# Three spills and six loads a tile for the stacked attention operands, with parts as views and idle matmuls in the last end

**Trace summary.** How to read it: one execution, slowest core, us unless ns; L and a number is a source line. 1 busy time by engine, 2 the same in 40 slices (tenths; PEclk the granted TensorE clock), 3 DMA queues, 4 the chain that set the end, 5 groups by cost and what they waited for, 6 DMA issues and landing times.

```text
span 118.1 us, 3834 instructions; the slowest of 8 cores (115.2 to 118.1 us)
## 1 busy us (share of the span) xinstructions
PE 99.0 (84%) x1195; PEld 66.3 (56%) x1195; DVE 71.8 (61%) x206; ACT 72.6 (62%) x189; POOL 44.4 (38%) x108
## 2 busy tenths in 40 slices
PE   4999949789899699898598879999979999969431
PEld 1556506375657387475366447666646666759220
DVE  4593798996537427851574677798847996110311
ACT  1322597689862635436359666846788989995230
POOL 7700050259632733645323784327032432224000
PEclk9999999999999958999999999999999999999965
DMA  1837998600000000226242124302600000000000
GB/s 38 204 101 169 215 174 162 103 24 0 6 3 6 0 0 14 52 76 136 64 133 75 33 57 126 88 18 62 160 27 6 0 28 6 0 0 6 22 0 22
DMA packets 6815, 7.13 MB, mean 60 GB/s; under 512 B 3851, under 2 KB 5259, under 8 KB 6796
## 3 DMA queue, kind: packets, MB, share of 16 engines
q1 hardware_dynamic: 6506, 6.64, 23.8%
q10 hardware_dynamic: 290, 0.24, 1.0%
HBM read 4.53 MB, written 1.05 MB: 47 GB/s over the span
## 4 chain that ended last, share of the span: by engine, by line
PE 58%; issue 12%; DVE 8%; ACT 7%; DMA 7%; SPq 2%; POOL 2%; DVEq 1%; ACTq 0%; POOLq 0%
PE ps L1180 9%; PE ps L1163 8%; PE ps L1132 6%; PE ps L879 5%; PE ps L1128 5%; DMA qs<-scratch 4%; DMA scratch<-parts 3%; ACT probs_ring L836 2%; PE ps L1091 2%; PE ps L961 2%; PE ps L1093 1%; POOL rstd L582 1%; PE ps L1198 1%; ACT squares L695 1%; PE ps L1204 1%
## 5 line engine op out<-in xcount | busy, mean ns | idle before, releaser
L1519 DVE TENSOR_REDUCE mrow<-ps 128x1 f32<-128x384 f32 (+3 forms) x44 | 26.0, 636 | 7.1 <-PE ps L1132 7.0
L836 ACT ACTIVATE probs_ring<-ps 128x512 f32<-128x512 f32 (+1 forms) x44 | 22.7, 561 | 2.8 <-PE ps L1163 2.6
L1163 PE MATMUL ps<-qs,ks 128*128 128x128 bf16 x160 | 15.0, 219 | 1.9 <-ACT probs_ring L836 1.6
L663 POOL TENSOR_SCALAR_AFFINE_SELECT probs_ring<-probs_ring 128x512 f32<-128x512 f32 x16 | 10.2, 644 | 15.1 <-ACT probs_ring L836 14.9
L1132 PE MATMUL ps<-ks,qs 128*128 128x128 bf16 (+3 forms) x64 | 15.4, 298 | 0.0
L1163 PEld LDWEIGHTS ps<-qs,ks 128*128 128x128 bf16 x160 | 10.7, 97 | 5.9 <-issue 4.9
L1128 PE MATMUL ps<-cbf 128*128 128x128 bf16 (+2 forms) x44 | 10.7, 243 | 2.8 <-DMA qs<-scratch 1.5
L1180 PE MATMUL ps<-probs_ring,va 128*32 128x128 f32 x320 | 11.3, 276 | 0.1
L879 PE MATMUL ps<-heat 128*128 128x512 bf16 x24 | 9.1, 503 | 1.5 <-POOL heat L533 1.5
L824 ACT ACTIVATE qs<-ps 32x512 bf16<-32x512 f32 x16 | 9.0, 586 | 2.0 <-PE ps L1142 1.8
L1180 PEld LDWEIGHTS ps<-probs_ring,va 128*32 128x32 f32 x320 | 8.1, 109 | 1.9 <-issue 1.3
(11 more groups left out here) (207 smaller groups left out, 209.3 us busy)
## 6 DMA issues: line engine op xcount, KB each, us to landing
ks<-scratch SPq DMA_DIRECT2D x12, 96.0 KB
qs<-scratch SPq DMA_DIRECT2D x4, 288.0 KB
qs<-zeros SPq DMA_DIRECT2D x1, 896.0 KB
scratch<-parts SPq DMA_DIRECT2D x24, 32.0 KB, 1.6
cs<-rope SPq DMA_DIRECT2D x2, 256.0 KB
ks<-head_rows SPq DMA_DIRECT2D x1, 512.0 KB
w<-weights SPq DMA_DIRECT2D x1, 384.0 KB, 3.1
ks<-zeros SPq DMA_DIRECT2D x1, 384.0 KB
```

What stands on the lines that cost most here:

```text
L663: pool.affine_select(diagonal, diagonal, [[0, 4], [1, P]], ALU.is_ge, 0.0, base=0, channel_multiplier=-1).then_inc(causal_ready, 1)
L836: act.activation(probs(c, n * m, m), ps[:, score_bank(c, n), 0:m * (c + 1) * P].rearrange("p (m n) -> p m n", m=m), ACT.Exp, scale=SCALE). ...
L1163: mm = pe.matmul(o[:, i, kt, :], ks[:, kt, h, :], qs[:, c, h, :], start=(i == 0 and kt == 0), stop=True, skip_group_check=True)
L1519: dve.tensor_reduce(mrow[:, c, h:h + m], ps[:, bank, 0:m * width].rearrange("p (m k) -> p m k", m=m), AX.X, ALU.max).then_inc(max_done, 1)
```

**Timings so far.**

| what | value |
|---|---|
| median of 3 runs | 120.29 us (119.31 to 121.3) |
| the profiled execution | 119.66 us |
| span of its slowest core | 118.1 us |
| TensorE matmuls, busy | 99.0 us, 84% |
| VectorE, ScalarE, GpSimd busy | 71.8, 72.6, 44.4 us |
| packets of all DMA queues | 6815, of which 3851 under 512 B |
| spills `scratch<-parts` | 24 of 32 KB |
| loads `ks<-scratch`, `qs<-scratch` | 12 of 96 KB, 4 of 288 KB |

**Reference program.**

```python
# x: (8, 512, 128)
def _L0_attn_a_ref(x, ...):     # gated linear attention, 8 heads of 16, then LayerNorm
    ...
def _L0_attn_b_ref(x, qkv_w, qkv_b, proj_w, proj_b):
    qkv = x @ qkv_w.T + qkv_b
    ...                          # 16 heads of 8
    q = q * cos + _rotate_half(q) * sin
    k = k * cos + _rotate_half(k) * sin
    scores = jnp.einsum('bhsd,bhtd->bhst', q, k) * scale
    ...                          # causal mask
    probs = jax.nn.softmax(scores, axis=-1)
    ctx = jnp.einsum('bhst,bhtd->bhsd', probs, v)
    ...
    return out @ proj_w.T + proj_b

def _L0_ffn_ref(x, weight):
    return jnp.einsum('bsi,oi->bso', x, jnp.sign(weight))

x = x + _L0_attn_a_ref(_layernorm(x), ...)
x = x + _L0_ffn_ref(_layernorm(x), L0_ffn_weight)
x = x + _L0_attn_b_ref(_layernorm(x), ...)
x = x + _L0_ffn_ref(_layernorm(x), L0_ffn_weight)
```

**Patch.** Queries and keys of a part are spilled in one transfer, so that a tile has three spills in place of six. Queries are loaded in three transfers with an outermost dimension of eight, one for each of the three rows that hold the same query part, in place of one with an outermost dimension of 24; the rows of `ks` and `qs` hold the same parts as before. The first two parts are now the upper 16 bits of the f32 words, read as a strided bf16 view, in place of rounded values. For all four tiles ScalarE copies them out, and VectorE forms both residues; before, VectorE did all of it for tiles 0 and 3, and ScalarE with GpSimd for tiles 1 and 2. In the last tile's end VectorE copies the transposed `xk` in place of ScalarE, and TensorE runs nine matmuls on a tile of zeros, between the steps of the chain. The four order strings are rearranged.

```diff
-        q_parts = scratch[:, 0].rearrange("c (d n) (h t) -> c d n h t", n=PARTS, h=HA)
-        k_parts = scratch[:, 1].rearrange("c (n d) (h t) -> c d n h t", n=PARTS, h=HA)
+        by_row = scratch.rearrange("c k (n r) (h t) -> c k n (r h) t", n=PARTS, t=P)
...
+        def upper(ap):
+            return ap.bitcast(BF16).rearrange("p n (t k) -> p n t k", k=2)[:, :, :, 1]
+        def rest(c):
+            return roped_qk[:, c % 2, :, 0, :]
...
                 for n in range(PARTS):
-                    sp.wait_ge(part_ready[c], n + 1)
-                    sp.dma_start(k_parts[c, :, n], parts[:, c, n, 1, :]).then_inc(k_spilled[n], 16)
-                    sp.dma_start(q_parts[c, :, n], parts[:, c, n, 0, :]).then_inc(q_spilled[c], 16)
+                    if n < 2:
+                        sp.wait_ge(part_ready[c], n + 1)
+                    else:
+                        sp.wait_ge(res_ready[c], 2)
+                    sp.dma_start(by_row[c, :, n].rearrange("k r t -> r k t"), parts[:, c, n, :, :]).then_inc(spilled[n], 16)
 
                 def key_part(m):
-                    sp.wait_ge(k_spilled[m], 16 * (c + 1))
+                    sp.wait_ge(spilled[m], 16 * (c + 1))
                     sp.dma_start(ks[m:K_USED:PARTS, c, :, :].rearrange("p h t -> p (h t)"),
-                                 k_parts[c, :, m].rearrange("d h t -> d (h t)").unsqueeze(1)
+                                 scratch[c, 1, m * DA:(m + 1) * DA, :].unsqueeze(1)
                                  .broadcast_to([DA, PARTS, HA * P])).then_inc(stacked[c], 16)
 
                 for m in range(PARTS):
                     key_part(m)
-                sp.wait_ge(q_spilled[c], PARTS * 16)
-                sp.dma_start(qs[0:K_USED, c, :, :].rearrange("p h t -> p (h t)"),
-                             q_parts[c].rearrange("d n h t -> (d n) (h t)").unsqueeze(1)
-                             .broadcast_to([DA * PARTS, PARTS, HA * P])).then_inc(stacked[c], 16)
+                for m in range(PARTS):
+                    sp.dma_start(qs[m:K_USED:PARTS, c, :, :].rearrange("p h t -> p (h t)"),
+                                 scratch[c, 0].rearrange("(n d) x -> d n x", n=PARTS)).then_inc(stacked[c], 16)
...
-                for n in range(2 if residues_aside(c) else 0):
-                    yield
-                    pool.wait_ge(part_ready[c], n + 1)
-                    residue(pool, c, n)
...
-                if residues_aside(c):
...
+                act.activation(parts[:, c, 0, :, :], upper(qkf[:, c, :, :]), ACT.Copy).then_inc(part_ready[c], 1)
+                yield
+                act.wait_ge(res_ready[c], 1)
+                act.activation(parts[:, c, 1, :, :], upper(rest(c)), ACT.Copy).then_inc(part_ready[c], 1)
...
-                if not residues_aside(c):
...
+                dve.tensor_tensor(rest(c), qkf[:, c, :, :], upper(qkf[:, c, :, :]), ALU.subtract).then_inc(res_ready[c], 1)
+                yield
+                dve.wait_ge(res_ready[c], 1)
+                dve.tensor_tensor(parts[:, c, 2, :, :], rest(c), upper(rest(c)), ALU.subtract).then_inc(res_ready[c], 1)
...
+            def warm(c, n):
+                for _ in range(n if c == LAST else 0):
+                    pe.matmul(ps[:, BK_E[0], :], heat[:, 0:P], heat[:, :], start=True, stop=True)
...
             def end(c):
                 yield
+                if c == LAST:
+                    pe.wait_ge(max_done, maxima_before(C - 1, 1) + MAX_GROUPS[C - 1])
+                warm(c, 1)
                 pe.wait_ge(ot_ready, c + 1)
...
+                warm(c, 2)
                 pe.wait_ge(ctx_ready, c + 1)
...
+                warm(c, 2)
                 pe.wait_ge(ct_ready, c + 1)
...
+                warm(c, 2)
                 pe.wait_ge(xk_full, c + 1)
...
+                warm(c, 2)
                 pe.wait_ge(xkt_ready, c + 1)
...
+                if c == LAST:
+                    yield
+                    dve.wait_ge(xkt_ps, c + 1)
+                    dve.tensor_copy(xkT[:, c, :], quarter(bank, 2)).then_inc(xkt_ready, 1)
```

More of the change, by code:

```diff
@@ L94 @@
 PE_ORDER = (
-    "hhbhhhhhhhfhhhfkkhkuhhhhfhhhkhhhkfddfuddyskuyysdysmdmyykmdhmsyosomymoyodmskwoswoyowyywxxzxwxtzwaatwzaxxz"
-    "xxaxxvtzxxzaavvvtazeaxxvxaxeaxexvexaxeaxxvtxxvxaxeaxaxaaatxeavxxaxeaxaxaeaxaxaxeaxxaxtvxaxaaxaxavaaatvva"
-    "eaaaeaeaaaevvveeeeee"
+    "hhbhhhhhhhhffkkhhkhhhhhhuhfukkhddfufddyskhysyhdysmdsmyykmhmdhsoyommdoyyomkwsowoywsywoyxxxzxwztwtaaxzxazx"
+    "xavxvvtxxwaazxvzteavxxeazxaxaexxeaaxexvxxvtxxvxaxeaxaxaaxetaaevxaxaxeaxaxaxaxaxeaxavtvxxaxaaxaxaxvaaaetv"
+    "aaeaaeaaaeavvveeeeee"
 )
 ACT_ORDER = (
-    "nvsskskkskkkkspssupsyskbkymsmsmmmyommooossomowowoywwoowwzwxxzaxwxzzwazwzaazxxaaexxaaeaaeeaaxeaxaaaaxxeaa"
-    "aaaaeaeaaaaxzxaaaaaaaxeaxaaaeaaaaaeeeeee"
+    "nvssskkkskkkksusspspyskbksmysmmmmomymosoommomsowowyowowowwzwxxzxxwawzazaazxzazaexxxazzeaaaeeaawxxeaaaaae"
+    "xxaaeaazaeaaaaaaxxaaaaaeaaxaxaeaaaaaaaeeeee"
 )
 DVE_ORDER = (
-    "ncncccccgcgcgcgkgcgkgggggkuuqqgsusqqysysysmymyqqymssosommymoyymssqqwsoowyywyxxxxzwwzxxzxxxxxxzzzexxexxzx"
-    "exxxexxxxxxexxexxxexxxxxxexxxxxxxeeeeeeee"
+    "ncncccccgcgcggcugkcgugkggggkugqsqsqqysysysmymsyysqmqosommmymoyyqswsqwooosoyywyxxxxzwwwzwxxxxzxxxxzezezxx"
+    "zxxexxxxexxxxxxexxeexxxxxxxxexxxxxxxxeeeeeeeee"
 )
 POOL_ORDER = (
-    "bnpbbpbsnuussmvmmsmosoososwowowtttzwtwzwazttzaaattaaaettattaaeattattaaaae"
+    "vbbbubpnsunsspmmmssooowsswwttwttmzaazattazttaaoeatatttaaeattaattzaaae"
 )
@@ L327, in hybrid_block @@
         va_ready = tile_sems("va_ready")
-        q_spilled = tile_sems("q_spilled")
-        k_spilled = [sem("k_spilled%d" % m) for m in range(PARTS)]
+        spilled = [sem("spilled%d" % m) for m in range(PARTS)]
         stacked = tile_sems("stacked")
@@ L805, in mid @@
                         square(c, 2, x1)
-                if residues_aside(c):
[L807 to L812, removed]
+                yield
+                act.wait_ge(made[c], QK_MADE)
+                act.activation(parts[:, c, 0, :, :], upper(qkf[:, c, :, :]), ACT.Copy).then_inc(part_ready[c], 1)
+                yield
+                act.wait_ge(res_ready[c], 1)
+                act.activation(parts[:, c, 1, :, :], upper(rest(c)), ACT.Copy).then_inc(part_ready[c], 1)
                 yield
@@ L852, in end @@
                     logs(c, 4, 1.0 / D ** 3)
-                yield
-                act.wait_ge(xkt_ps, c + 1)
-                act.activation(xkT[:, c, :], quarter(bank, 2), ACT.Copy).then_inc(xkt_ready, 1)
+                if c < LAST:
+                    yield
+                    act.wait_ge(xkt_ps, c + 1)
+                    act.activation(xkT[:, c, :], quarter(bank, 2), ACT.Copy).then_inc(xkt_ready, 1)
             interleave(ACT_ORDER, v=over(spread_vectors, 0), n=over(norm, 0), u=over(setup, 0), b=over(bias_row, 0), s=over(front, 0), k=over(features, 0), p=over(before_block, 0),
@@ L1113, in maxima @@
                         if n == 0 and f == 0:
-                            pe.wait_ge(stacked[c], (1 + PARTS) * 16)
+                            pe.wait_ge(stacked[c], 2 * PARTS * 16)
                         if before == 0:
@@ L1485, in mid @@
                 if c >= 2:
-                    dve.wait_ge(part_ready[c - 2], PARTS)
+                    dve.wait_ge(part_ready[c - 2], 2)
+                    dve.wait_ge(res_ready[c - 2], 2)
                 dve.wait_ge(tables_in, 32)
@@ L1495, in mid @@
                                   ALU.add).then_inc(made[c], 1)
-                if not residues_aside(c):
[L1497 to L1508, removed]
+                yield
+                dve.wait_ge(made[c], QK_MADE)
+                dve.tensor_tensor(rest(c), qkf[:, c, :, :], upper(qkf[:, c, :, :]), ALU.subtract).then_inc(res_ready[c], 1)
+                yield
+                dve.wait_ge(res_ready[c], 1)
+                dve.tensor_tensor(parts[:, c, 2, :, :], rest(c), upper(rest(c)), ALU.subtract).then_inc(res_ready[c], 1)
             def maxima(c):
```

**After the run.** Run time went up by 1.7%.

The changed kernel takes 121.48 us (median of 4 runs, 121.21 to 121.79), the kernel before 119.97 us (119.31 to 121.3); the ratio is 1.0167, with a 95% interval of 1.0087 to 1.0246. The ratios leave out executions in which a whole die ran at a lower clock and those over 1.5% above the fastest of the same kernel, so a median beside them can be a few tenths off the ratio. The profiled execution of the changed kernel is the one of 121.22 us.

The account below looks back on a forecast made before the run. The prediction took the wait for tile 0's stacked operands, then TensorE, as the limit; 120.3 - 1.5 (front) - 0 (middle) - 0.8 (end) gave 118.0 us, and a better fill 117.8 us, range 115.8 to 120.2.

Parts of the forecast that it names:

- The order: Rearranged order strings of the engines: a slightly better fill, taking the forecast from 118.0 to 117.8 us.
- The sum: Whole kernel: 120.3 us less 1.5 at the front and 0.8 at the end, giving 118.0 us before the better fill.
- The start: Tile 0's spills and loads before the first maxima matmul: maxima near 55.5 us, not 57.55; 1.5 of 2 us counted.
- The middle: GpSimd loses work, ScalarE and VectorE gain operations of about 0.4 us; TensorE hardly waits for either, counted as 0.
- The end: Last tile: VectorE's earlier xk copy about 0.4 us, held clock 0.4 us more; together 0.8 us saved.
- The slower side: Six loads crowd queue and DMA engines, tile 1's spills hold TensorE up 3 us: 122.8 us; chance of slower 0.08.

**Why the prediction was wrong.**

**The order, taken as a slight gain of 0.2 us, was the step that failed, and it decided the outcome.** The main cause of the slower time is that the rearranged order took three idle matmuls (on a tile of zeros) out of the wait of 1.05 us between TensorE's first transposes and the gate products of the linear attention. With that hole a core can come to the full TensorE clock only at about 17 us. The one such core whose trace was kept ran its first products at half the clock (2.06 us against 1.14 for the eight value products), was 2.7 us late by the first `am` (VectorE's product of decay and scores in the linear attention) and ended 3.5 us after the others; 0.7 us of that fell near 70 us, where the same core had half the clock once more. In each of the four executions one to three of the eight cores had such a span, 119.5 to 120.2 us, where the others had 117.0 at most, and the time is that of the slowest.

With only those three idle matmuls put back, the changed kernel took 118.33 us in place of 121.48, and none of 32 spans was above 116.8. With the hole as the only change, the kernel before showed the same durations on its slowest core and took 1.0097 times as long (1.003 to 1.0164); that time alone would prove little, as the kernel before has long cores without the hole too. Of 16 traced cores with the hole two had the slow products, of 48 without it none.

The sum followed one core and the changed functions; it never set the two order strings side by side at their beginning, where the idle matmuls of the kernel before stand, and it did not ask what the slowest of eight cores adds.

The Trainium skill, TensorE: Matmul & The Clock Gate, Part 1, has the rule behind it: "the default state is throttled, and activity releases the throttle". The trace agrees so far as it goes: with no hole every traced core was at the full clock in its value products, and after a hole of 1.05 us one core had 1.06 us and another 1.90 for the same eight gate products. That page of the Trainium skill adds that the rise varies from run to run and puts its cost below 1% of a typical kernel; here the late rise put a core 2.7 us behind in a span of 116.1, 2.3%, and the measurement decides.

**The start was predicted at 1.5 us saved; 0.5 to 0.6 us of it stayed.** The prediction had the maxima start 9.6 us after the first spill. They started 10.2 us after it in place of 11.3, and 10.0 with only the new transfers and the new end. But TensorE was bound by other work as well. With only the transfers changed, the stretch from the first maxima matmul to the last values grew from 51.6 to 52.0 us, and on three of the eight cores a wait of up to 1.0 us for `ytmp`, a tile of the linear attention, took the place of the wait for the operands. Of 1.0 us earlier, 0.5 us came through to the end (91.9 us in place of 92.4 from the first `am` on; 91.0 in place of 91.6 with the new end in both). The term was too large because it counted most of the earlier start as saved, on the ground that TensorE is saturated behind it, when the work ahead of it had to be done in any case.

**The middle was predicted at 0, and for the upper 16 bits as views in place of rounded parts that held.** With the old orders and all the rest of the change the kernel took 117.83 us, with only the transfers and the end changed 117.26, within the intervals, and from the first `am` on both take 91.0 us (medians of the cores). The new order has 92.8 us there, 1.8 us more, and what makes them is not shown: TensorE's listed waits between 54 and 108 us come to 4.7 us with it and 4.4 without. The kernel's time does not show this loss either. With the hole filled, the new order gave a ratio of 0.9814 (0.973 to 0.9898) and the old order one of 0.987 (0.9778 to 0.9962).

**The end was predicted at 0.8 us and gave 0.9.** From the last start of a values weight load to the end it takes 8.0 to 8.1 us in place of 8.9 to 9.3, in every kernel with the idle matmuls and VectorE's copy, and in none without. The rows bear out both halves, on one core each: the copy starts 0.10 us after the transpose in place of 0.58, and the last product takes 0.46 us in place of 0.77. No run has one half without the other.

**The slower side was named with the wrong mechanism.** It was to come from six loads that crowd the queue. With the transfers alone the kernel took 118.35 us, a ratio of 0.9832, and two cores in place of seven waited for a load.

What stays open: how often the late clock strikes. All four executions of the changed kernel had a span above 119 us, and six of ten with the hole alone in the kernel before, but so had seven of fourteen without the hole, so that spans do not tell it. Open in part, too, is why the last end and the transfers, each alone 1.7% faster, are 1.75% together, when the stretches of the trace show 0.8, 0.5 and 1.4 us. One reason is in the rows: the profiled execution of the kernel before reached the first `am` at 24.3 us and those of these three kernels at 23.3 to 23.7, with the same work up to there. The kernel before took 119.97, 120.64 and 119.5 us in the three sets in which it ran, so these ratios carry 0.8 to 1% of uncertainty each.

**What to carry to other kernels.**

When the order of an engine changes, compare the first 20 us too: idle matmuls that keep TensorE busy ahead of its first clock rise are part of the schedule, and a hole of 1.05 us there put one core of this kernel 2.7 us behind. On eight cores look at the span of each before reading the trace of one: a kernel whose typical core is as fast as before can be slower by its worst core. A long core is only a hint: the same instructions with twice the duration show what happened to it. A transfer that lands earlier is worth only what the engine behind it can't do in the meantime.

**What the runs showed of the hardware.**

The late rise struck some cores and not others with the same instructions at the same times: cores 1 and 2 of the changed kernel reached the gate products at 10.63 and 10.59 us after equal work and an equal wait, and one ran them in 1.06 us and the other in 1.90. With three idle matmuls in that wait, all 48 traced cores of six kernels had the full clock by the value products that follow (1.14 us).

The granted clock of the profile does not show it: the page has a full clock in the first slices of that core, and windows of core 2 from 12 to 18 us read 1.00 while its matmuls took twice as long as those of core 1.

```profile
12.00:15.00 3.00, 3.00 (x13) 2.48 (x13) 2.35 (x9) 0.51 (x2) 0.49 (x2) 1.00 0.74 191
15.00:18.00 3.00, 3.00 (x7) 1.16 (x6) 1.62 (x7) 1.23 (x2) 0.26 (x2) 1.00 0.96 152
```

(Columns: stretch, length, busy time and count of PE, PEld, DVE, ACT, POOL, granted clock, DMA share, GB/s.) In this trace only the durations tell the clock ahead of the first rise.
